# Half B's turn behind the fourth gate, idle transposes and a product around it, in the seam between attention and the second feed-forward

### What is the reference?

```python
def _L0_ffn_ref(hidden_states, Wg, Wu, Wd):      # 8 experts, hidden 128, FFN 512
    def expert_step(acc, w):
        wg, wu, wd = w
        h = jax.nn.silu(x @ wg) * (x @ wu)
        return (acc + h @ wd, None)
...
x = L0_attn_X                                     # (8, 512, 128) float32
x = x + 0.5 * _L0_ffn_ref(_layernorm(x, axis=-1), ...)
x = x + _L0_attn_ref(_layernorm(x, axis=-1), ...) # 16 heads, differential softmax, its own layernorm on the output
x = x + 0.5 * _L0_ffn_ref(_layernorm(x, axis=-1), ...)
```

### What does the change do?

`END_TURNS` is defined in both versions and used only in the new one. `keep_clock(n)` issues n transposes of the identity into a PSUM bank that nothing reads. `Z_TURN` goes. GpSimd makes unit 0's low part (`low_h(NC)`) before the last power instead of behind it. TensorE's order becomes: units 0, 1, 2, four idle transposes, unit 3, three idle transposes, half B's turn, unit 0's down product, the wait for `z_hi`, units 4 to 7 with the down products of units 1, 2 and 3 behind the units 4, 5 and 6, none behind unit 7, and from unit 8 on as before.

```diff
--- before.py
+++ after.py
@@ -194,10 +194,9 @@
 
 
     IDLE_TURNS = [(26, 4, 4), (22, 3, 7)]
-    END_TURNS = (6, 6)
+    END_TURNS = (4, 3)
 
     HEAD = FC
-    Z_TURN = 2
 
     def unit_half(g):
 
@@ -478,8 +477,10 @@
             if i in LATE_STEP:
                 split_low(LATE_U, LATE_STEP[i])
         for norm in (("y", 0, 0), ("z", 2, 0), ("y", 0, 1), ("z", 2, 1)):
+            if norm == NORMS[-1]:
+                low_h(NC)
             norm_scale(norm)
-        for n in range(HEAD):
+        for n in range(1, HEAD):
             low_h(NC + n)
         feed_forward(1)
 
@@ -927,16 +928,21 @@
             pe.wait_ge(w_split, lo_count(NE) - 1)
             for n in range(NC + HEAD + DOWN):
                 g = NC + n
+                if n == HEAD - 1:
+                    keep_clock(END_TURNS[0])
                 if n == HEAD:
+                    keep_clock(END_TURNS[1])
+                    transpose_half(2, 1)
+                    down(NC)
                     pe.wait_ge(z_hi_done, HALVES * 3)
                 if n < NC + HEAD:
                     if n >= 2 * HEAD and chunk_of(g) % FC == 0:
                         pe.wait_ge(w_split, lo_count(chunk_of(g) // FC) - 1)
                     gate_up(g, (z_lo_done, HALVES * 2 + n // HEAD + 1) if n in (0, HEAD) else None)
-                if n >= DOWN:
+                if HEAD <= n < 2 * HEAD - 1:
+                    down(g - HEAD + 1)
+                elif n >= 2 * HEAD:
                     down(g - DOWN)
-                if n == Z_TURN:
-                    transpose_half(2, 1)
             for half in range(HALVES):
                 pe.wait_ge(dT_copied, HALVES + half + 1)
                 turn_back(half).then_inc(dT_back, 1)
```

### What did one profiled run look like?

One profiled execution on the slowest core, in us unless ns is written; L12 is line 12 of the kernel. 1 busy time (PEld: TensorE's weight loads), 2 busy tenths in 40 slices (PEclk: granted clock), 3 DMA queues, 4 the chain that ended last, 5 costly groups with the idle time before them and its releaser, 6 DMA issues.

```text
span 333.0 us, 5237 instructions; the slowest of 8 cores (331.3 to 333.0 us)
## 1 busy us (share of the span) xinstructions
PE 317.2 (95%) x1653; PEld 216.0 (65%) x1653; DVE 261.4 (78%) x499; ACT 260.4 (78%) x574; POOL 222.0 (67%) x207
## 2 busy tenths in 40 slices
PE   8999999999898999999999999999899699999996
PEld 8688788887455554555554555555467688888884
DVE  3876888886889898899988888988886667666663
ACT  2878888884689987999989899898972467777762
POOL 2535777993199796999998898879951435555510
PEclk9999999999999999999999999999999899999999
DMA  6496655330000020000300000000000003233000
GB/s 169 135 237 168 161 153 162 99 94 3 0 2 2 0 94 3 0 0 2 79 19 0 0 2 1 3 0 0 2 0 4 0 0 96 94 94 95 2 0 32
DMA packets 21533, 16.74 MB, mean 50 GB/s; under 512 B 3289, under 2 KB 17410, under 8 KB 21506
## 3 DMA queue, kind: packets, MB, share of 16 engines
q1 hardware_dynamic: 21506, 16.41, 17.6%
HBM read 16.14 MB, written 0.26 MB: 49 GB/s over the span
## 4 chain that ended last, share of the span: by engine, by line
PE 79%; DVE 13%; ACT 4%; POOL 2%; issue 1%; DVEq 0%; POOLq 0%
PE psA L996 12%; PE psA L35 8%; PE psA L36 8%; PE psA L39 8%; PE psO L1022 8%; PE psT L1013 7%; PE psY L35 5%; PE psY L39 5%; PE psY L36 5%; DVE neg_max L612 4%; PE psM L35 3%; DVE e L619 2%; PE psT L878 2%; PE psM L39 2%; PE psM L36 2%; DVE q_lo L602 1%
## 5 line engine op out<-in xcount | busy, mean ns | idle before, releaser
L612 DVE TENSOR_REDUCE neg_max<-psA 128x1 f32<-128x512 f32 x128 | 81.9, 681 | 10.4 <-PE psA L996 9.9
L809 ACT ACTIVATE e<-psA,neg_max 128x512 f32<-128x512 f32 x128 | 87.2, 695 | 3.2 <-DVE neg_max L612 2.5
L544 DVE TENSOR_TENSOR e<-psA,e 128x512 f32<-128x512 f32 (+1 forms) x68 | 44.8, 659 | 36.5 <-ACT e L747 22.8
L453 POOL TENSOR_TENSOR e<-e 128x512 f32<-128x512 f32 x48 | 63.2, 1318 | 5.6
L747 ACT ACTIVATE e<-psA 128x512 f32<-128x512 f32 (+1 forms) x68 | 39.0, 574 | 26.6 <-PE psA L39 24.6
L447 POOL TENSOR_SCALAR e<-e,recips 128x512 f32<-128x512 f32 x48 | 42.4, 883 | 18.4 <-DVE recips L616 18.3
L816 ACT ACTIVATE room<-psT 128x512 f32<-128x512 f32 x60 | 36.6, 610 | 9.2 <-PE psT L1013 9.0
L425 POOL TENSOR_TENSOR wd_lo<-raw_d,wd_hi 128x512 fp32r<-128x512 f32 x15 | 20.3, 1354 | 30.8 <-ACT wd_hi L731 30.8
L1013 PE MATMUL psT<-ident,e 128*128 128x128 f32 x240 | 39.3, 286 | 0.1
L1013 PEld LDWEIGHTS psT<-ident,e 128*128 128x128 f32 x240 | 25.2, 140 | 21.9 <-issue 20.1
L996 PEld LDWEIGHTS psA<-k_hi,q_hi 64*128 64x128 f32 x128 | 12.0, 183 | 34.2 <-issue 17.8
(11 more groups left out here) (198 smaller groups left out, 736.5 us busy)
## 6 DMA issues: line engine op xcount, KB each, us to landing
raw_g<-in_L_ffn_Wg_dram SPq DMA_DIRECT2D x16, 256.0 KB, 2.8
raw_u<-in_L_ffn_Wu_dram SPq DMA_DIRECT2D x16, 256.0 KB, 3.3
raw_d<-in_L_ffn_Wd_dram SPq DMA_DIRECT2D x16, 256.0 KB, 4.8
room<-in_L_attn_Wq_dram SPq DMA_DIRECT2D x4, 256.0 KB, 6.5
room<-in_L_attn_Wk_dram SPq DMA_DIRECT2D x4, 256.0 KB, 6.8
room<-in_L_attn_Wv_dram SPq DMA_DIRECT2D x2, 256.0 KB, 6.0
room<-in_L_attn_Wo_dram SPq DMA_DIRECT2D x2, 256.0 KB, 6.1
x_a<-in_L_attn_X_dram SPq DMA_DIRECT2D x2, 128.0 KB, 2.6
```

The costliest lines, as they stand in the source:

```text
L453: nc.gpsimd.tensor_tensor(e1[:, i % E1], e1[:, i % E1], e2[:, i % E2], ALU.add).then_inc(probs_pool, 1)
L544: nc.vector.tensor_tensor(hid[:, g % 2, at], psU[g % 2][:, at], gate[:, g % 2, at], ALU.mult).then_inc(hid_done, 1)
L612: nc.vector.tensor_reduce(neg_max[:, i % E1, n:n + 1], psA[i % 2][:, n], axis=AX_X, op=ALU.max, negate=True).then_inc(max_done, 1)
L809: nc.scalar.activation(e, psA[i % 2][:, n], ACT.Exp, bias=neg_max[:, i % E1, n:n + 1], accum_out=sums[:, i % E1, n:n + 1]).then_inc(exp_do ...
```

### How long did it take before?

| | before |
|---|---|
| median of 3 runs | 334.81 us |
| the profiled execution's own time | 334.76 us |
| its span on the slowest core | 333.0 us |
| PE busy | 317.2 us (95%) |
| DVE busy | 261.4 us (78%) |
| ACT busy | 260.4 us (78%) |
| POOL busy | 222.0 us (67%) |
| PE in the chain that ended last | 79% |
| span by core | 331.3 to 333.0 us |

### What was expected?

TensorE was taken to bound the stretch. The first full-width unit would start at 262.95 + 3.7 + 0.3 = 266.95 us, 2.05 us earlier, about 1.6 from the clock; forecast 332.75 us, 8 times in 10 between 331.9 and 334.1.

### Faster or slower?

New time over old: 0.9952, so close to no change.

| | before | after |
|---|---|---|
| median of the undisturbed executions | 334.8 us | 333.3 us |
| ratio of these, 95% interval | | 0.9952 (0.9938 to 0.9967) |
| the profiled execution's own time | 334.76 us | 332.73 us |
| its span on the slowest core | 333.0 us | 330.9 us |
| span by core | 331.3 to 333.0 us | 329.6 to 330.9 us |

The change is faster by 0.48%, or 1.6 us (0.0048 x 334.8); the interval is 1.1 to 2.1 us. The five undisturbed executions took 332.73, 332.73, 333.28, 333.32 and 333.72 us, each 1.8 us over the span of its slowest core. In every execution of the first four experiments and in five of eight of the last two, one or both dies were slowed well ahead of the seam, so a time is compared only where both dies were undisturbed, a core's span only on an undisturbed die, and the stretch of the seam, which that left untouched, on every core.

The account below looks back on a forecast made before the run.

Parts of the forecast that it names:

- clock held: Behind TensorE's gap before half B's turn: unit 3 and seven idle transposes keep the clock up, about 1.6 us.
- GpSimd's low part out of z's way: Under VectorE's statistics instead of beside z: z pair 0.6 us instead of 0.99, unit 4's third gate matmul 0.4 us earlier.
- order of the products, less the new wait: Before the first full-width unit: 31 half-width steps left instead of 34, at 0.12 us, less about 0.3 us lost waiting.
- The remaining wait for VectorE's hidden value of unit 1: In the gap, before unit 3's up product: value needed at about 260.6 us, some 0.4 us of idleness left.
- The prediction's way to the other side: GpSimd delays the statistics, down-product waits cost over 1 us, clock still falls: 335.3 us; slower by over 0.2%, chance 0.04.
- The down product in the wait for z_hi: Unit 0's down product fills the wait unit 3 filled before, leaving 31 steps instead of 34.
- The wait for GpSimd's low part of unit 1: In the half-width steps behind half B's turn: low part ready only at about 263.6 us, about 0.3 us lost.
- What reaches the end: From the first full-width unit on the chain is TensorE's, so the 2.05 us won should reach the end.

Follow-up runs that it names:

- the first four experiments: After without idle transposes: 10.29 to 11.71 us stretch; before with GpSimd's part alone: 10.49 to 11.99; before with 16 transposes alone: 10.84 to 10.88; after, GpSimd's part undone: 10.68 to 10.72.
- the last two: Repeats: kernel before with 16 idle transposes alone, 333.32 us; kernel after without its seven idle transposes, 333.88 and 333.98 us.

### Why was the prediction right, and where a term was off?

The forecast was 332.75 us, between 331.9 and 334.1; the median after the change is 333.3 us, from 334.8.

**The main cause.** The kernel is faster because TensorE no longer loses its clock behind its wait for half B, the second half of the rows that attention hands to the second feed-forward. Before, it idled 2.50 us until VectorE's z, the normalised rows of half B, came. Then its granted clock was 0.53 from 263.4 to 267.0 us, and a step of a half-width matmul (256 columns) took 0.21 us instead of 0.12. After, the granted clock is 1.00 there. With 16 idle transposes put into the gap of the kernel before, and nothing else changed, the stretch from the first half-width to the first full-width gate matmul took 10.84 to 10.88 us instead of 12.07 to 12.39. That is 1.5 of the 2.07 us by which the slowest core's stretch shrank in the profiles (12.37 to 10.30 us). The same edit shortened the mean of the longest span among a die's four cores by 1.1 us on one chip and by 1.3 us on another.

**The sum, term by term.** The first term is for the slowest core before, whose stretch took 12.37 us. The stretches of the other kernels differ by 0.04 us or less from core to core, and the middle of each is taken.

| term | predicted | measured | shown by |
|---|---|---|---|
| clock held | 1.6 us | 1.5 us | transposes alone: 12.37 to 10.86 us |
| GpSimd's low part out of z's way | 0.4 us | 0.39 us | undone in the kernel after: 10.31 against 10.70 us |
| order of the products, less the new wait | 0.06 us (0.36 - 0.3) | 0.16 us | 10.86 us with transposes alone to 10.70 us with the order changed too |
| sum | 2.05 us | 2.07 us | the two profiles |

**The clock would hold.** Right, and for the transposes' sake. The prediction counted on unit 3 (one gate and up product, put into the gap) and seven idle transposes together. The kernel after without its seven transposes kept the clock on seven core executions of sixteen and lost it on nine; with them it kept it on all eight profiled cores, and in its five undisturbed executions no core's mean clock was under 0.998, where the cores with a fall showed 0.992 to 0.995. Unit 3 in the gap was thus not enough by itself. The remaining wait for VectorE's hidden value of unit 1 was forecast at 0.4 us and was 0.54 us. It did no harm.

**GpSimd's low part slowed z.** Right. The z pair took 0.99 us with GpSimd's subtraction, which makes the low part of unit 0, beside it and 0.60 us once that had moved. Put back in the kernel after, it took 1.00 us again. The prediction's way to the other side, that the subtraction would hold up VectorE's statistics instead, did not come true: they took 0.48 us before and 0.49 us beside it. The Trainium skill, page "GPSIMD Engine Reference", section "Key points", says that GpSimd shares its SBUF interfaces with VectorE and contends with VectorE instructions in a 2-port perf mode or with two SBUF inputs. The case agrees as far as it goes: z, a tensor with per-partition scalars in SBUF, was slowed by 0.39 us, and the statistics were not. Which of the two conditions z meets, no run shows.

**The down product in the wait for z_hi.** Unit 0's down product now runs while TensorE waits for ScalarE's copy of half B. The mechanism was right and its price was off. Three steps of 0.12 us left the path, 0.36 us. The wait for GpSimd's low part of unit 1, which the next down product needs, was put at 0.3 us, and cost 0.18: the down product started 0.20 us after the last up matmul, and its second matmul came 0.22 us after its first, where steps take 0.12 (0.08 + 0.10). The low part was ready at 263.48 us, where 263.6 was forecast.

**What reaches the end.** The prediction carried the 2.05 us to the end unchanged. In the profiled execution they arrived: 334.76 to 332.73 us. The median of five gained less, 334.8 to 333.3, against 332.75 forecast. This step was too simple, because the time is that of the core that ends last, and cores do not enter the stretch together. In the two profiles they enter it at 255.05 to 256.63 and 255.32 to 256.54 us, in the experiments as late as 257.01 us on an undisturbed die. Two causes of this are in the traces, both far ahead of the change.

The first is the 26 idle transposes with which TensorE opens the kernel. They took from 4.42 to 5.81 us, as on cores 0 and 7 before:

```profile
1.55 4.42 PE L878 MATMUL psT<-ident 128*128 128x128 f32 x26 [1.55 <-POOL ident L463]
```

```profile
1.55 5.81 PE L878 MATMUL psT<-ident 128*128 128x128 f32 x26 [1.55 <-POOL ident L463]
```

On all sixteen cores of the two profiles the first gate matmul of the first feed-forward comes 1.48 to 1.62 us behind their end, and on fifteen of them the stretch begins 247.54 to 247.75 us after that matmul (248.09 us on the other). The input is not what the late cores waited for: on core 5 before, the first two pieces of z were ready at 5.64 us, and their turn began only at 7.09 us, behind the transposes. Between 5 and 6 us core 0 of that profile did 11 matmuls and core 7 did seven, with the clock column at 1.00 for both, so why the pace differed stays open.

The second is a weight load of the first feed-forward. In the second profile of the transposes alone, cores 2 and 7 entered the stretch 248.28 and 248.77 us after their first gate matmul and had the longest spans, 331.5 and 331.4 us. On core 7 ScalarE waited until 19.87 us for the load, on core 5 until 17.58 us:

```profile
19.87 0.63 ACT L731 ACTIVATE wg_hi<-raw_g 128x512 fp32r<-128x512 f32 x1 [3.56 <-DMA raw_d<-in_L_ffn_Wd_dram]
```

Core 7 had been 0.33 us ahead of core 5 and was 0.87 us behind it from 28 us on, up to the stretch. The slowest spans of the five undisturbed executions after were 330.9 to 331.9 us. Since the stretch itself was the same within 0.02 us on all eight cores, a late entry by one of these two ways is the likely reason; no trace of the slower executions was taken, so for them it is argued and not shown.

### What carries over to other kernels?

Where an engine with a clock that can fall waits, price the gap by its length and by what the work behind it then costs: here 2.5 us of waiting cost another 1.2 to 1.5 us. The cheapest cure is idle work up to shortly before the awaited value comes (here the 16 transposes left 0.75 us); pulling real work into the gap gained only 0.16 us more here, and by itself left the clock to chance. When one instruction takes much longer than its siblings (here 0.99 us against 0.60), look for what the neighbour engine runs beside it, and move that under an instruction that does not mind. And a gain on every core is not a gain of the same size in the time, when the cores arrive at the changed place at different times.

### What did the runs show of the hardware that was not expected?

In the kernels between the one before and those with transposes, whether the clock fell differed from core to core. With 2.50 us of waiting in one piece it fell on eight of eight cores; with 2.11 us on six of eight; with unit 3's two products in the gap and no transposes, on four of eight and then on five of eight. With transposes it fell on none of 32 cores, in four profiles of three kernels. In these profiles the same kernel on the same chip had cores at either level, so the profile of one core could have shown either. A fall cost 1.1 to 1.5 us of the stretch, not one fixed amount: 12.07 to 12.39 us against 10.86 in the kernel before, 11.43 to 11.71 against 10.30 in the kernel after without transposes. Why a given core kept its clock was not tested.

The low clock did not come in the gap but behind it. On the slowest core before, TensorE was at work again from 261.83 us, its steps from 262.37 to 262.84 us still took 0.11 to 0.12 us, and only behind 263.34 us did they take 0.21 us and more. In a timeline the slow steps thus stand some 1.5 us away from the wait that went ahead of them.
